# An attention step's fillers moved between its transpose pairs, with PSUM banks in fixed roles

## The diff under test

TensorE's list: both fillers of a step now stand between turn(1) and turn(2), and the next step's scores stand directly behind turn(3). PSUM: scores always use banks 0 to 3, and the transposes banks 4 and 5. Waits: scores of row r wait for the exponent of the same row of the step before; a transpose waits for the copy of the previous one out of its bank. ScalarE's list has keep(0) behind two exponents and keep(2) behind all four. VectorE's list takes all four maxima first, then keep(1), and ends with keep(3).

```diff
--- before.py
+++ after.py
@@ -73,7 +73,6 @@
 NVDIST = SEQ - 1 + NEAR * P - P + 1
 QUAD = 32
 RELS = HALF // RQ // NROW * RGROUP
-PAIRS = ((0, 1, 2), (2, 0, 1), (1, 2, 0))
 TABLES = 3
 PIECES = ("q", "k", "v")
 PAIR = 2 * QUAD
@@ -206,7 +205,7 @@
 
         def bank_of(n, r):
 
-            return 2 * PAIRS[n % 3][r // 2] + r % 2
+            return r
 
         def pieces_by(n):
 
@@ -505,12 +504,7 @@
 
                 for r in range(NROW):
                     if n:
-                        if r == 0:
-                            pe.wait_ge(S["pt_act"], 2 * (n - 1)) if n > 1 else None
-                        elif r == 1:
-                            pe.wait_ge(S["pt_dve"], 2 * (n - 1)) if n > 1 else None
-                        else:
-                            pe.wait_ge(S["prob"], NROW * (n - 1) + r - 1)
+                        pe.wait_ge(S["prob"], NROW * (n - 1) + r + 1)
                     if far < SEQ:
                         whole(r, far, SEQ, KC, True)
                     else:
@@ -533,11 +527,9 @@
 
                 t = n - 1
                 pe.wait_ge(S["norm"], NROW * t + r + 1)
-                if r < 2:
-                    pe.wait_ge(S["prob"], NROW * t + r + 3)
-                else:
-                    pe.wait_ge(S["pt_act" if r == 2 else "pt_dve"], 2 * t + 1)
-                to = 2 * PAIRS[n % 3][2] + r % 2
+                if n > 1 or r > 1:
+                    pe.wait_ge(S["pt_dve" if r % 2 else "pt_act"], 2 * t + r // 2)
+                to = NROW + r % 2
                 for c in range(NCHUNK):
                     m = pe.transpose(ps[:, to, c * P:(c + 1) * P], PROB[:, t % 2, r, c * P:(c + 1) * P], ident[:, :])
                 m.then_inc(S["tr"], 1)
@@ -636,27 +628,24 @@
                 if phase == 1 and k >= 0:
                     relative_values(4 * k + 2)
                     relative_values(4 * k + 3)
+                    values(k, 0)
                 elif phase == 2 and k >= 0:
                     values(k, 1)
+                    values(k, 2)
                 elif phase == 3 and k >= 0:
                     values(k, 3)
+                    gather(k)
                 elif phase == 0:
                     if k >= 0:
                         output(k)
                     if n < STEPS:
                         next_piece(n)
+                    if 0 <= k + 1 < BLOCKS:
+                        relative_values(4 * k + 4)
+                        relative_values(4 * k + 5)
                 if 1 <= n <= STEPS:
                     turn(n, 2)
                     turn(n, 3)
-                if phase == 1 and k >= 0:
-                    values(k, 0)
-                elif phase == 2 and k >= 0:
-                    values(k, 2)
-                elif phase == 3 and k >= 0:
-                    gather(k)
-                elif phase == 0 and 0 <= k + 1 < BLOCKS:
-                    relative_values(4 * k + 4)
-                    relative_values(4 * k + 5)
             layer_norm(3, 0)
             experts(1, 1)
 
@@ -785,7 +774,7 @@
                 t = n - 1
                 act.wait_ge(S["tr"], NROW * t + r + 1)
                 act.activation(PT[:, t // 2 % SLOTS, :, r, P * (t % 2):P * (t % 2 + 1)],
-                               ps[:, 2 * PAIRS[n % 3][2] + r % 2, :].rearrange("p (c q) -> p c q", c=NCHUNK), ACT.Copy).then_inc(S["pt_act"], 1)
+                               ps[:, NROW + r % 2, :].rearrange("p (c q) -> p c q", c=NCHUNK), ACT.Copy).then_inc(S["pt_act"], 1)
 
             def sums(h):
                 act.wait_ge(S["acc"], h + 1)
@@ -794,16 +783,16 @@
             for n in range(STEPS + 5):
                 if n % 4 == 0 and n >= 8:
                     sums(n // 4 - 2)
-                if 1 <= n <= STEPS:
-                    keep(n, 0)
                 if n < STEPS:
                     exponent(n, 0)
                     exponent(n, 1)
                 if 1 <= n <= STEPS:
-                    keep(n, 2)
+                    keep(n, 0)
                 if n < STEPS:
                     exponent(n, 2)
                     exponent(n, 3)
+                if 1 <= n <= STEPS:
+                    keep(n, 2)
             layer_norm(3, 0)
             gates(1)
 
@@ -1025,7 +1014,7 @@
                 t = n - 1
                 dve.wait_ge(S["tr"], NROW * t + r + 1)
                 dve.tensor_copy(PT[:, t // 2 % SLOTS, :, r, P * (t % 2):P * (t % 2 + 1)],
-                                ps[:, 2 * PAIRS[n % 3][2] + r % 2, :].rearrange("p (c q) -> p c q", c=NCHUNK)).then_inc(S["pt_dve"], 1)
+                                ps[:, NROW + r % 2, :].rearrange("p (c q) -> p c q", c=NCHUNK)).then_inc(S["pt_dve"], 1)
 
             def own_rows(h):
                 dve.wait_ge(S["or_"], 2 * (h + 1))
@@ -1064,29 +1053,28 @@
             dve.memset(ps[:, 6, :], 0.0).then_inc(S["ov_zero"], 1)
             for n in range(STEPS + 5):
                 if n < STEPS:
-                    greatest(n, 0)
+                    for r in range(NROW):
+                        greatest(n, r)
                 if 1 <= n <= STEPS:
                     keep(n, 1)
                 if n < STEPS:
-                    greatest(n, 1)
+                    invert(n, 0)
+                    invert(n, 1)
                 if n % 4 == 0 and n >= 8:
                     add_output(n // 4 - 2)
                 if n < STEPS:
-                    invert(n, 0)
                     next_piece(n, 0)
-                if 1 <= n <= STEPS:
-                    keep(n, 3)
-                if n < STEPS:
-                    greatest(n, 2)
-                    invert(n, 1)
-                    greatest(n, 3)
                     invert(n, 2)
                 h = (n - 4) // 2 if n % 4 == 0 else (n - 3) // 2
-                if n % 4 < 2 and 0 <= h < HALVES:
+                if n % 4 == 1 and 0 <= h < HALVES:
                     own_rows(h)
                 if n < STEPS:
                     next_piece(n, 1)
                     invert(n, 3)
+                if n % 4 == 0 and 0 <= h < HALVES:
+                    own_rows(h)
+                if 1 <= n <= STEPS:
+                    keep(n, 3)
             layer_norm(3, 0)
             gates(1, 1)
```

## What the kernel has to compute

```python
x = x + _L0_attn_a_ref(_layernorm(x), ...)
x = x + _L0_ffn_ref(_layernorm(x), Wr, A, Bw)
x = x + _L0_attn_b_ref(_layernorm(x), ...)     # below
x = x + _L0_ffn_ref(_layernorm(x), Wr, A, Bw)

# _L0_attn_b_ref
Q = (x @ Wq.T + bq).reshape(B, L, H, dk).transpose(0, 2, 1, 3)   # K, V likewise
rel_pos = jnp.arange(L)[None, :] - jnp.arange(L)[:, None] + (MAX_LEN - 1)
rel_k = relative_k[rel_pos]
rel_v = relative_v[rel_pos]
scores = jnp.einsum('bhld,bhrd->bhlr', Q, K) * scale
scores = scores + jnp.einsum('bhld,lrd->bhlr', Q, rel_k)
attn = jax.nn.softmax(scores, axis=-1)
out = jnp.einsum('bhlr,bhrd->bhld', attn, V)
out = out + jnp.einsum('bhlr,lrd->bhld', attn, rel_v)
return out.transpose(0, 2, 1, 3).reshape(B, L, D) @ Wo.T + bo
```

## Baseline

| what | value |
|---|---|
| median of 3 runs | 658.38 us (658.12 to 660.83) |
| the profiled execution's own time | 658.56 us |
| span of the profile | 656.8 us |
| TensorE matmul, PE | 597.2 us busy, 91% |
| VectorE, DVE | 432.3 us, 66% |
| ScalarE, ACT | 352.7 us, 54% |
| GpSimd, POOL | 330.0 us, 50% |
| a row's maximum (DVE) / exponent and its sum (ACT) | 677 ns / 684 + 197 ns |
| a row's copy to PT, ACT / DVE | 594 / 691 ns |
| reciprocal (DVE), scaling of a row (POOL) | 157, 1041 ns |
| starts of the scores of two steps following each other | 401.17 and 407.29 us |
| chain that ended last, share by engine | PE 82%, DVE 10%, ACT 4% |

### One profiled run, no edit

One profiled execution on the slowest core, in us unless ns is written; L12 is line 12 of the kernel. 1 busy time (PEld: TensorE's weight loads), 2 busy tenths in 40 slices (PEclk: granted clock), 3 DMA queues, 4 the chain that ended last, 5 costly groups with the idle time before them and its releaser, 6 DMA issues.

```text
span 656.8 us, 22716 instructions
## 1 busy us (share of the span) xinstructions
PE 597.2 (91%) x9988; PEld 367.0 (56%) x9988; DVE 432.3 (66%) x996; ACT 352.7 (54%) x802; POOL 330.0 (50%) x344
## 2 busy tenths in 40 slices
PE   5897899498799999999999999999999999999746
PEld 2343344254556665766666576665667766565614
DVE  0797443457786766778676667877666787666243
ACT  4947642332656565565655466565555665556040
POOL 7000040306767676566767666577765665556030
PEclk9898999789999999999999999999999999999897
DMA  6060000000010110001011000111100000000001
GB/s 186 2 193 1 0 0 1 0 0 1 1 35 18 40 46 19 2 4 34 22 46 37 19 3 3 35 34 35 34 19 4 2 4 3 3 3 1 4 0 64
DMA packets 6209, 15.80 MB, mean 24 GB/s; under 512 B 1002, under 2 KB 1064, under 8 KB 5856
## 3 DMA queue, kind: packets, MB, share of 16 engines
q1 hardware_dynamic: 5664, 14.18, 7.1%
q0 software_dynamic: 448, 0.17, 0.4%
HBM read 12.48 MB, written 1.90 MB: 22 GB/s over the span
## 4 chain that ended last, share of the span: by engine, by line
PE 82%; DVE 10%; ACT 4%; issue 2%; DMA 1%; SPq 0%; DVEq 0%
PE ps L542 18%; PE ps L527 13%; PE ps L495 10%; PE ps L583 9%; PE ps L566 7%; PE ps L599 2%; PE ps L592 2%; PE ps L370 2%; PE ps L385 2%; PE ps L402 2%; PE ps L445 2%; PE ps L373 2%; PE ps L450 2%; PE ps L446 2%; DVE neg_max L1017 1%
## 5 line engine op out<-in xcount | busy, mean ns | idle before, releaser
L352 POOL TENSOR_TENSOR PROB<-PROB,inv_sum 128x512 f32<-128x512 f32 x256 | 262.3, 1041 | 157.6 <-DVE inv_sum L1021 157.6
L780 ACT ACTIVATE PROB<-ps,neg_max 128x512 f32<-128x512 f32 x256 | 174.6, 684 | 92.2 <-DVE neg_max L1017 92.1
L1017 DVE TENSOR_REDUCE neg_max<-ps 128x1 f32<-128x512 f32 x256 | 172.5, 677 | 3.6 <-PE ps L527 2.1
L1027 DVE COPY PT<-ps 128x512 f32<-128x512 f32 x128 | 88.5, 691 | 87.5 <-PE ps L542 85.7
L542 PE MATMUL ps<-ident,PROB 128*128 128x128 f32 x1024 | 140.1, 279 | 4.7 <-DVE PT L1027 1.4
L542 PEld LDWEIGHTS ps<-ident,PROB 128*128 128x128 f32 x1024 | 110.7, 141 | 57.9 <-POOL PROB L352 28.4
L787 ACT ACTIVATE PT<-ps 128x512 f32<-128x512 f32 x128 | 76.1, 594 | 97.5 <-PE ps L542 96.5
L527 PE MATMUL ps<-RK,QR 64*32 64x512 f32 (+11 forms) x2048 | 96.5, 485 | 0.0
L323 POOL TENSOR_TENSOR X<-X,XN 128x512 f32<-128x512 f32 x12 | 14.8, 1267 | 127.2 <-DVE C L822 69.9
L527 PEld LDWEIGHTS ps<-RK,QR 64*32 64x32 f32 x2048 | 31.2, 106 | 55.7 <-issue 51.9
L566 PE MATMUL ps<-PT,RV 128*32 128x64 f32 x3328 | 55.1, 223 | 4.9 <-issue 2.4
(11 more groups left out here) (177 smaller groups left out, 567.4 us busy)
## 6 DMA issues: line engine op xcount, KB each, us to landing
XN<-q_all SPq DMA_DIRECT2D x48, 128.0 KB
RV<-relv_all SPq DMA_DIRECT2D x1, 2560.0 KB, 13.2
WL<-weights_in SPq DMA_DIRECT2D x1, 1060.0 KB, 10.2
X<-x_in SPq DMA_DIRECT2D x4, 256.0 KB, 3.6
out<-X SPq DMA_DIRECT2D x4, 256.0 KB, 2.5
q_all<-QB SPq DMA_DIRECT2D x3, 256.0 KB, 2.0
W<-weights_in SPq DMA_DIRECT2D x1, 708.5 KB, 12.2
RK<-relk_all SPq DMA_DIRECT2D x2, 256.0 KB
```

The source lines that it names most:

```text
L352: pool.tensor_tensor(prob, prob, inv_sum[:, n % 2, r:r + 1].to_broadcast([P, SEQ]), ALU.mult).then_inc(S["norm"], 1)
L780: act.activation(PROB[:, n % 2, r, :], ps[:, bank_of(n, r), :], ACT.Exp, bias=neg_max[:, n % 2, r:r + 1], accum_out=row_sum[:, n % 2, r:r ...
L1017: dve.tensor_reduce(neg_max[:, n % 2, r:r + 1], ps[:, bank_of(n, r), :], AX_X, ALU.max, negate=True).then_inc(S["max"], 1)
L1027: dve.tensor_copy(PT[:, t // 2 % SLOTS, :, r, P * (t % 2):P * (t % 2 + 1)], ps[:, 2 * PAIRS[n % 3][2] + r % 2, :].rearrange("p (c q) -> p ...
```

## Measured

Change in run time: +1.3%.

The changed kernel takes 668.52 us (667.11 to 671.32, 4 runs) against 659.61 us (658.12 to 662.63, 4 runs) for the kernel before: a ratio of 1.0134, with a 95% interval of 1.0082 to 1.0187. The profiled execution took 667.11 us, its span is 665.1 us.

What follows compares the result with a forecast made beforehand. The prediction took TensorE to set the attention loop's pace. Stalls of 13 us, less about 1 us of old waits there and 1 to 2 us of other old waits, plus 1 us, gave +11 us: 669 us, range 662 to 677.

Steps and rivals of the forecast that it cites:

- Nine stalls behind the projection: In the attention loop, relative_values waits for VectorE's copy out of bank 7: 9 stalls of 1.8, 1.4 and 1.1 us, 13 us.
- VectorE's queue: In the step starting at 407.29, VectorE starts its maxima at about 1.7 us and ends the piece's copy at 6.6.
- Fixed roles just fit, 1 us: In the loop, scores(n) wait for the exponents of step n-1; that just fits, with 1 us allowed over the whole loop.
- At most the 3.3 us of old waits can be won: TensorE's waits between 220 and 600 us come to 3.3 us, so moving its work about wins at most that.
- The total: Whole kernel: +11 us, 669 us, range 662 to 677; chance of slower 0.85, within 0.5% 0.10.
- Scores behind a pair start 0.2 us sooner, 654 us: Other side: scores 0.2 us sooner in 64 steps (-13 us), stalls only 1.0 us (9 us): 654 us; chance of faster 0.05.

## Looking back

### Why the prediction was right in its total, and which of its steps missed

The main cause of the slowdown is one wait, which comes nine times. In three of the four sequences, every fourth step but the first, TensorE projects a piece (q, k or v) of the next sequence into PSUM bank 7, and the change puts the relative values, which write the same bank, right behind it. They must wait for VectorE's copy. In the changed kernel's trace these nine waits come to 9.2 us, and the nine steps are 10.0 us longer; the time rose from 659.6 to 668.5 us. With the relative values alone put back behind the second pair of transposes, the nine steps lost 9.2 of these 10.0 us. With the whole change kept and only the pieces projected two steps earlier, the loop (from the scores of the first step to those of the last) went from 446.4 back to 438.7 us (437.5 before), and the time to 662.6 us.

- **"Nine stalls behind the projection": right in mechanism and count, too large in size.** The prediction put the stalls at 1.8, 1.4 and 1.1 us, 13 us in all. The waits were 3.8 us for the three q pieces, 2.8 for k and 2.6 for v, 9.2 us in all. The oversized term is VectorE's queue: in the step that the prediction had worked out, VectorE's work from the first maximum to the copy took 3.4 us (416.81 to 420.19) where it had allowed 4.2; of this the four maxima took 2.48 us, not 2.8. The copy began 5.2 us into the step (420.19 - 414.98) and not 5.9. So eight of the nine stalls are little more than the bare way there and back, here 0.16 us to VectorE's start, the copy of 0.74 and 0.15 back. The ninth, at the first q piece, is 1.7 us: there is no output projection in that step yet, the projection is over earlier, and TensorE waits for the queue. With the projection put 0.9 us earlier everywhere, ahead of the output projection, the same shows: the nine steps' excess fell only from 10.0 to 6.7 us.
- **"Fixed roles just fit, 1 us": it held for the change as a whole, but for an incomplete reason.** The prediction weighed only the scores' wait for the exponents, and that showed as one wait of 1.3 us at the loop's start; the first two steps are 1.5 us longer. It missed that the second pair of transposes waits for the copy of the first out of its bank, which ScalarE now makes behind two exponents. From 220 to 600 us the second filler between the pairs hides that wait. With the roles fixed and the fillers where they had been, TensorE waited 14.8 us for this copy and the kernel took 674.6 us. With only the relative values of the even half put back, the nine steps recovered, but TensorE waited 8.0 us for such copies (3.4 in the change) and the kernel took 671.5 us (its loop 444.9, and 2.8 us more than in the change ahead of the loop, in code that is the same).
- **"At most the 3.3 us of old waits can be won": too low as a bound.** It assumed that without waits there is nothing to win. But the first of two fillers side by side is done sooner: of two groups of values in one step, it took 0.87 us before the second (463.55 to 464.42) and 0.99 before a pair of transposes (454.01 to 455.00 in the kernel before). TensorE's 31 steps with such a pair of fillers are 2.9 us shorter in all, which no list of waits had shown. The end of the loop gave another 2.9 us; it lies outside the 220 to 600 us that the bound was read from, and two waits there shrank by 1.0 us each.
- **The total: right by luck in part.** Loop and end together grew by 6.1 us in the traces, where the prediction had +11: the stalls were 4 us smaller, and the gains larger. Another 1.8 us in these two traces lie ahead of the loop, in code that is the same, and 0.4 behind. The prediction also started from 658.4 us for the kernel before, which came out at 659.6 in the comparison. So 669 forecast and 668.5 measured agree better than the terms do.
- **"Scores behind a pair start 0.2 us sooner, 654 us", the way to the other side:** this did not come. Scores behind a pair of transposes start as late after the pair's start as a filler does (465.41 to 466.43 in the change, 455.00 to 456.02 in the kernel before, both 1.02 us); the 0.11 us that a step gained came between the two fillers, and the stalls were there.

TensorE did not go around the wait: in one such step of the changed kernel it stood idle for 1.05 us (420.03 to 421.08) before the relative values, while the transposes behind them in its list had their inputs scaled by 418.03. The Trainium skill says in "PSUM — Partial Sum Buffer", section "Engine vs sequencer instructions", that the other engines' queues are strictly first in, first out, and that TensorE's matmuls start in program order too; the trace agrees, with VectorE's copy at 423.52 us, behind four maxima, a copy and two reciprocals, in the kernel with the projection ahead of the output projection, where its input was ready by 422.71.

What stays open: with the pieces projected earlier the kernel is still 0.5% above the kernel before (1.0025 to 1.0081). Its loop and end together take 464.6 us, those of before 464.9 us, so in these two traces nothing of it lies there; the first matmul came at 9.4 us instead of 6.2, ahead of all changed code. The mean granted clock of its ten executions was 0.963 to 0.968, and that of the kernel before 0.966 to 0.974; the latter's executions at 0.966 to 0.968 took 659.1 to 662.9 us, those of the former 660.8 to 663.5. So at a like clock hardly a difference is left, but these are three executions against five. Why the one kernel is found at the lower clock more often was not tried.

### What to carry to other kernels

Before two fillers are put side by side, list what bank or buffer each writes and who empties it: an engine that waits only 3.3 us in 380 has no slack to pay for even a 1 us round trip, and what stood between the two was doing work as a cover. Here it paid to move the producer two steps earlier (662.6 us), and not to move the consumer back (671.5 us). A new order of work and a new assignment of banks can belong together, each costly alone (59 and 17 us in the loop here) and much cheaper as a pair (9 us, and 1 us once the piece had moved), so undoing one half does not measure the other.

### What the runs showed that was not expected

VectorE's finishing of a q piece, four operations one behind the other, got twice as slow: 3.25 us instead of 1.66 in one step. All twelve operations from QB to QKD, the kernel before first, the changed kernel second (ns, min/median/max):

```profile
L1000 DVE TENSOR_SCALAR QKD<-QB,own_head x12: 475/477/480, 189.8 to 418.0; 128x512 f32<-128x512 f32 x12
```

```profile
L989 DVE TENSOR_SCALAR QKD<-QB,own_head x12: 474/958/1266, 190.0 to 423.7; 128x512 f32<-128x512 f32 x12
```

The median hides two kinds. In the new order they fall together with GpSimd's scaling of the probabilities; one that does, and then the last of the four, which does not (start, us):

```profile
421.04 1.31 POOL L351 TENSOR_TENSOR PROB<-PROB,inv_sum 128x512 f32<-128x512 f32 x1
...
421.37 1.27 DVE L989 TENSOR_SCALAR QKD<-QB,own_head 128x512 f32<-128x512 f32 x1
```

```profile
423.73 0.47 DVE L989 TENSOR_SCALAR QKD<-QB,own_head 128x512 f32<-128x512 f32 x1
```

The first ends at 422.63, 0.28 us behind GpSimd's. In the change seven of the twelve begin while a scaling runs and end 0.28 us behind its end; six of these take 1.26 us. Two begin in the last 0.12 us of a scaling and take 0.49. The three last ones, with no scaling beside them, take 0.47. VectorE's masks out of PSUM take 0.41 us beside a scaling (424.36 to 425.40) as they do in the kernel before, so not every operation is held up. The Trainium skill states in "SBUF — State Buffer", section "SBUF: two separate sides", that VectorE and GpSimd share one pair of SBUF ports under an exclusive lock, which VectorE takes in a mode that uses two ports or with two inputs in SBUF, and that the one that comes second is blocked for the whole instruction. The 1.26 us beside 0.47 and the common 0.28 us agree with that; no run here shows VectorE's mode or separates the ports from another cause. In the change this was off TensorE's path, with the piece two steps earlier it cost some 2 us: one wait of 1.3 us at the first piece and two of 0.3 at the other q pieces.

The other surprise is the 0.11 us that a step gains when two fillers stand side by side, seen in 26 of 31 steps. It shows only in kernels that have both the change's filler order and the fixed roles; with rotating pairs the steps grow by their waits, and with the fillers apart it is absent. What it comes from was not tried.
